# GpSimd clears first and selects behind the normalisation; a seventh bias slab, later coefficients and weights

## What was changed

GpSimd clears the selections' memory and the slabs' unused columns at its start, before it waits for the identity, and builds the selections once the normalisation is done. In the second attention its first cut also comes behind the normalisation. On VectorE the first five coefficient steps move behind the copy to `hT` and two cuts. The ring has seven slabs, of which the last is asked for behind the first stores; the weight pieces are loaded and cut one head later. Two semaphores (of `mu` and `bv`) become one, and the scratch for dynamic DMA is halved.

```diff
-NSLAB = 6
+NSLAB = 7
-W_AT = (2, 3, 4, 5, 7, 8, 9, 10)
+W_AT = (3, 4, 5, 6, 8, 9, 10, 11)
-CUT_AT = (4, 5, 6, 7, 9, 10, 11, 12)
+CUT_AT = (5, 6, 7, 8, 10, 11, 12, 13)
...
     def pool_selections(self, pool):
-        pool.memset(self.k.sel_flat, 0.0).then_inc(self.sel_done, 1)
         pool.wait_ge(self.sel_done, 1)
...
                     sp.wait_ge(ext_stored, 32)
-                    for d in range(NSLAB):
+                    for d in range(NSLAB - 1):
                         load_slab(d)
                     for u in (KC + 1, 1):
                         store_parts(u)
                     store_neg(0)
+                    load_slab(NSLAB - 1)
...
                     dve.memset(k.v32[:, :, :, 0:1], 1.0).then_inc(k.v_ones, 1)
+                dve.wait_ge(turned, (layer + 1) * KC)
+                dve.tensor_copy(hT[:, 1, :], mbank[0][:, 1, :]).then_inc(turn_taken, 1)
+                pr.cut_unit(dve, layer, KC)
+                if biased:
+                    pr.cut_unit(dve, layer, 0)
                 if biased:
                     th, wr, wi = (k.const[:, C_QUANTUM + n * FT:C_QUANTUM + (n + 1) * FT] for n in range(3))
                     then(dve.tensor_scalar(tcount[:, 0, :], th, 1.0 / TWO_PI, None, ALU.mult))
...
-                dve.wait_ge(turned, (layer + 1) * KC)
-                dve.tensor_copy(hT[:, 1, :], mbank[0][:, 1, :]).then_inc(turn_taken, 1)
-                pr.cut_unit(dve, layer, KC)
-                if biased:
-                    pr.cut_unit(dve, layer, 0)
-                if biased:
                     then(dve.tensor_scalar(half[:, 0, :], rem[:, 2, :], 1.0 / TWO_PI, None, ALU.mult))
...
                 if biased:
                     pool.memset(k.ones[:, :], 1.0).then_inc(ones_done, 1)
+                    pool.memset(k.sel_flat, 0.0).then_inc(pr.sel_done, 1)
+                    pool.memset(slabh[:, :, SLAB_USED:SLAB], 0.0).then_inc(keys_done, 1)
                     pool.wait_ge(ident_in, 16)
...
                     pool.wait_ge(ones_done, 5)
+                    pool.wait_ge(normed, (norm0 + 1) * NT)
                     pr.pool_selections(pool)
-                    pool.memset(slabh[:, :, SLAB_USED:SLAB], 0.0).then_inc(keys_done, 1)
                 else:
+                    pool.wait_ge(normed, (norm0 + 1) * NT)
                     pr.cut_unit(pool, layer, 1)
-
-                    pool.wait_ge(normed, (norm0 + 1) * NT)
```

More of the change, by code:

```diff
@@ L396, in attention_layer @@
         x_in, ctx_in, w0_in = [s(f"x{i}") for i in range(2)], s("ctx"), [s(f"w{n}") for n in range(3)]
-        const_in, ident_in, keys_in, mu_in, ones_done, keys_done, stats, bias_scaled, bv_added = map(
-            s, ("const", "ident", "keysin", "mu", "ones", "keys", "stats", "biasscaled", "bvadded"))
+        const_in, ident_in, keys_in, ones_done, keys_done, stats, bias_scaled, bv_added = map(
+            s, ("const", "ident", "keysin", "ones", "keys", "stats", "biasscaled", "bvadded"))
         ext_cut, ext_stored = map(s, ("extcut", "extstored"))
@@ L557, in _ @@
                         if c == 5:
-                            sp.dma_start(mu[:, :, :], a["L1_ffn_mu"]).then_inc(mu_in, 16)
-                            sp.dma_start(k.bv[0:1, :], a["bv"]).then_inc(k.bv_in, 16)
+                            sp.dma_start(mu[:, :, :], a["L1_ffn_mu"]).then_inc(k.mu_bv_in, 16)
+                            sp.dma_start(k.bv[0:1, :], a["bv"]).then_inc(k.mu_bv_in, 16)
                         if c == 2:
@@ L981, in _ @@
                 if biased:
-                    dve.wait_ge(mu_in, 16)
+                    dve.wait_ge(k.mu_bv_in, 32)
                     dve.wait_ge(k.w_low, 2 * WP)
@@ L1136, in _ @@
                         pe.wait_ge(mixed, f - HB + 1)
-                        pe.wait_ge(k.bv_in, 16)
+                        pe.wait_ge(k.mu_bv_in, 32)
                         for t in range(2 * (f - FT), 2 * (f - FT) + 2):
@@ L1626, in flamingo_kernel @@
         k.turned, k.turn_taken = k.sem("at_turned"), k.sem("at_turntaken")
-        k.mu_taken, k.mu_root, k.bv_in = map(k.sem, ("mu_taken", "mu_root", "bv_in"))
+        k.mu_taken, k.mu_root, k.mu_bv_in = map(k.sem, ("mu_taken", "mu_root", "mu_bv_in"))
         k.vectors_in, k.w1_in, k.w_high, k.w_low, k.gate_done, k.bias_gated, k.v_ones, k.bo_added, k.added = map(
@@ L1695 @@
     maps = [lay_out(inputs, core) for core in range(NCORES)]
-    nc = bacc.Bacc("TRN2", target_bir_lowering=False, num_devices=NCORES, dynamic_dma_scratch_size=4096)
+    nc = bacc.Bacc("TRN2", target_bir_lowering=False, num_devices=NCORES, dynamic_dma_scratch_size=2048)
     build_program(nc, {name: v.shape for name, v in maps[0].items()})
```

## The computation

```python
x = x + tanh(g_xattn[0]) * L0_xattn(_layernorm(x), ctx, ctx, ...)   # adds rel_emb[h, i - j + 124 clipped] to the scores
x = x + tanh(g_ffn[0])   * L0_ffn(_layernorm(x), ...)               # "quantum" feed-forward:
#     q = hidden + (cos(th)*wr + sin(th)*wi) * wi * sin(th + 0.1*hidden) * 0.1;  relu(q) @ W2 + b2
x = x + tanh(g_xattn[1]) * L1_xattn(_layernorm(x), ctx, ...)        # no position term, output projection
x = x + tanh(g_ffn[1])   * L1_ffn(_layernorm(x), ...)               # soft mixture of 16 experts
```

## Where the time went without the edit

| what | us |
|---|---|
| time, median of 3 runs | 318.37 |
| the profiled execution's own time | 315.67 |
| its span on the slowest core (core 6; cores 299.7 to 313.9) | 313.9 |
| TensorE busy | 269.6 (86%) |
| VectorE busy | 216.7 (69%) |
| ScalarE busy | 164.1 (52%) |
| GpSimd busy | 145.5 (46%) |
| stretch 66 to 86 us: TensorE busy, matmuls, granted clock | 16.05 of 20, 126, 0.85 |
| stretch 106 to 126 us: TensorE busy, matmuls, granted clock | 20.00 of 20, 216, 1.00 |

### One profiled run, no edit

The page is one execution under the profiler, slowest core; times in us unless marked ns, Lnnn a source line. Parts: engine busy times, 40 slices in busy tenths (PEclk is TensorE's granted clock), DMA queues, the critical chain, the costliest instruction groups (busy, mean ns, idle before and its releaser), DMA issues. The chain is left out here.

```text
span 313.9 us, 5467 instructions; the slowest of 8 cores (299.7 to 313.9 us)
## 1 busy us (share of the span) xinstructions
PE 269.6 (86%) x2002; PEld 174.2 (55%) x2002; DVE 216.7 (69%) x435; ACT 164.1 (52%) x325; POOL 145.5 (46%) x191
## 2 busy tenths in 40 slices
PE   0459779997799999978889989779999998999895
PEld 0224344464466667646576833225777775647595
DVE  3946856653668889984999955897777749574203
ACT  3206746655346667737775453336777766333510
POOL 0922524644199979704634776046474746100000
PEclk9968999999679999999999999966999978999978
DMA  6699427299445461102500036340000000500000
GB/s 137 176 133 252 166 59 145 50 129 225 108 121 144 136 183 34 35 0 72 129 2 0 2 110 157 123 112 3 5 1 3 3 1 3 208 13 0 0 2 33
DMA packets 18039, 25.22 MB, mean 80 GB/s; under 512 B 1847, under 2 KB 13148, under 8 KB 17884
## 3 DMA queue, kind: packets, MB, share of 16 engines
q1 hardware_dynamic: 17724, 24.77, 31.5%
q10 hardware_dynamic: 288, 0.10, 0.1%
HBM read 20.12 MB, written 4.69 MB: 79 GB/s over the span
## 5 line engine op out<-in xcount | busy, mean ns | idle before, releaser
L746 ACT ACTIVATE prob<-a_sb 128x512 f32<-128x512 f32 x128 | 75.6, 597 | 49.2 <-PE a_sb L601 27.6
L1051 POOL TENSOR_TENSOR remn<-prob 128x512 f16<-128x512 f32 x52 | 58.1, 1123 | 47.8 <-ACT prob L746 47.7
L594 PE MATMUL a_sb<-qs,ks 98*128 98x512 bf16 x128 | 52.6, 412 | 3.5 <-DMA qs<-a_negT 1.8
L851 DVE CUSTOM_DVE_ANT_0 a_mb<-a_mb,a_slabh 128x512 f32<-128x512 f32 x64 | 42.8, 713 | 12.0 <-issue 11.9
L579 PE MATMUL a_mb<-ks,qs 96*128 96x512 bf16 x128 | 41.7, 410 | 7.2 <-DVE a_mx L851 3.1
L856 DVE TENSOR_REDUCE a_mx<-a_mb 128x2 f32<-128x1024 f32 x32 | 38.5, 1220 | 11.7 <-PE a_mb L579 11.6
L875 DVE TENSOR_TENSOR remn<-prob 128x512 f16<-128x512 f32 x44 | 41.6, 965 | 4.6 <-ACT prob L746 4.6
L629 PE MATMUL a_ob<-v,prob 128*128 128x49 bf16 x384 | 33.9, 190 | 2.5 <-DVE remn L875 2.5
L599 PE MATMUL a_sb<-a_slabh,anti 128*128 128x256 f32 (+1 forms) x64 | 36.0, 563 | 0.0
L625 PEld LDWEIGHTS a_ob<-v,prob 128*128 128x128 f32 x256 | 35.2, 201 | 0.6
L629 PEld LDWEIGHTS a_ob<-v,prob 128*128 128x128 bf16 x384 | 29.0, 101 | 9.2 <-DVE remn L875 3.0
(11 more groups left out here) (243 smaller groups left out, 494.3 us busy)
## 6 DMA issues: line engine op xcount, KB each, us to landing
a_slabh<-bias_high SPq DMA_DIRECT2D x16, 320.0 KB, 5.6
a_slabl<-bias_low SPq DMA_DIRECT2D x16, 160.0 KB, 8.1
a_work<-in_L_ffn_W SPq DMA_DIRECT2D x8, 256.0 KB, 5.8
wt<-in_L_w SPq DMA_DIRECT2D x7, 256.0 KB, 6.1
key_stacks<-part SPq DMA_DIRECT2D x3, 384.0 KB, 2.5
qs<-query_stacks SPq DMA_DIRECT2D x2, 576.0 KB, 6.5
ks<-key_stacks SPq DMA_DIRECT2D x2, 576.0 KB, 7.3
qs<-in_L_ffn_w SPq DMA_DIRECT2D x1, 1024.0 KB
```

What stands on the lines that cost most here:

```text
L594: mm = pe.matmul(sbank[n % 2][:, :], k.ks[0:KALL, d, kt * P:kt * P + P], k.qs[0:KALL, d, :], start=True, stop=True)
L746: act.activation(prob[:, d % 2, kt, :], sbank[n % 2][:, :], ACT.Exp).then_inc(exp_done, 1)
L851: ins = dve.tensor_tensor_reduce(out=mbank[step % 2][:, m, :], in0=mbank[step % 2][:, m, :], in1=back, scale=1.0, scalar=LOWEST, op0=ALU.a ...
L1051: pool.tensor_tensor(remn[:, c % 2, kt, :], prob[:, c % 2, kt, :], high[:, c % 2, kt, 1::2], ALU.subtract).then_inc(lo_pool, 1)
```

## On the chip

Change in run time: -3.7%.

The kernel after takes 305.62 and 306.05 us against 317.03 to 318.37 before: ratio 0.9632, 95% interval 0.9576 to 0.9688, which is 306.1 us on the median of 317.76.

What follows compares the result with a forecast made beforehand. Bounds: a serial chain at the head from normalisation through transposes to projections, and bias slabs' arrival in heads 2 to 4 of the first attention. 5 + 6 + 1 = 12 us off 318.4 gives 306 us, range 299 to 313.

Steps and rivals of the forecast that it cites:

- First attention: Heads 2 to 4: a seventh buffer and later weights cut VectorE's slab waits of 3.52 and 5.31 us; 6 us gained.
- The share of two thirds: First attention: two thirds of VectorE's slab waits count as gain, as TensorE was busy 16 of 20 us; 6 us.
- Head: Kernel start: normalisation ends about 1.9 us earlier, the copy feeding the projections gains 4.8 us more; net 5 us.
- 1.5 to 2 us back: Head: loss from five coefficient steps between second cut and first maxima, some waiting for GpSimd's cuts; 1.5 to 2 us.
- Second attention: Its start: normalisation ran beside a GpSimd cut, which moves behind it; 1 us gained.
- The way to no gain: Delayed coefficients eat the head's gain and slabs stall one head later; about 316 us; chance of within 2% 0.17.

## Afterwards

### Why the prediction was right, and where its steps were wrong

The forecast was 306 us, from 5 us at the head, 6 us in the first attention and 1 us in the second. The time is 305.6 to 306.1 us (ratio 0.9632), 11.7 us less. That the sum came out is in part luck. Between the slowest cores of the traced executions the three steps gave 4.30, 7.83 and -0.22 us, and 1.78 us were lost in a stretch that the sum left out. One step has the wrong sign, one came near for a wrong reason, and a term was too small.

The main cause of the gain is that the bias slabs arrive in time, by the seventh buffer together with the weights one head later. With these alone, and all engine orders as before, the kernel took 308.7 to 309.0 us (beside it the kernel before took 312.6 to 314.2), and its median core 302.4 us. The median core of the kernel before is at 307.2, with the engine orders alone it stayed at 307.5, and with the whole change it is 301.4. Of the two the buffer counts for more: without it, and the rest of the change kept, the median core is at 304.9, and without the later weights at 302.8. The engine orders pay only on top of the slabs: then no core has a late head, and the cores at 305.8 to 307.2 us go. How the 11.7 us divide is not known more closely, since the kernel before took 312.6 to 318.4 us on different occasions. The joined semaphores and the smaller scratch were not tested by themselves.

- First attention (VectorE waits for slabs, and two thirds of that are counted: 6 us): that the slabs were late and that the seventh buffer cures it is right. With six slabs the cores waited 9.9 to 14.4 us for them, with the whole change 0 to 2.6, and with seven slabs and the weights at their old heads 0 to 2.5; with six slabs and the later weights the waits stayed at 11.5 to 12.7. The share of two thirds is wrong, and the row that it goes by holds only 3.95 us of idle time of TensorE. On the slowest core TensorE lost 3.25 us more to idle time than in the kernel after. The rest of the 7.83 us, 4.58, is TensorE's clock: behind a 10 us stretch in which it was busy for 6.54 us, the granted clock was 0.51 for the next 10 us, and the same 739 matmuls took 80.59 us instead of 76.01. The prediction had no clock in it, so that 6 us lies near 7.83 is luck. On three cores of the kernel before VectorE waited 11.7 to 13.1 us and the granted clock stayed at 1.00, and their attention took 79.1 to 80.2 us where the slowest core took 85.5. The medians of eight cores went from 81.3 to 77.4.
- That the weights belong to this step was only touched on. With seven slabs and the weights at their old heads no core waited over 2.5 us for slabs, yet three of six cores took 81.5 to 84.9 us instead of 78.3 to 78.6; on the two slowest of these TensorE waited 3.0 and 3.4 us for a 4 KB store in the crowded queue.
- Head (VectorE is held by GpSimd, and the copy stands behind a held step: 5 us net): shown. The slowest core's copy starts at 12.79 us instead of 18.76, and its first exponential comes 4.30 us earlier. But the rows were those of the slowest core, and the step took them for the kernel: on three of eight cores VectorE's tiles were through before GpSimd began to clear, no step was held for longer than 1.9 us, and the first exponential came at 38.8 to 39.4 us. Those cores lost 2 to 3 us by the change; all now lie at 41.3 to 42.7. The gain at the head is that no core is late any more. It counts only when the slabs keep up: with the engine orders alone the waits for slabs were 12.7 to 16.3 us.
- Of that step the term "1.5 to 2 us back" for the coefficients behind the cuts was too small. They run from 21.40 to 24.47 us, and from the copy to the first exponential the median core took 29.8 us where before it took 27.1. With the five steps put back in front and the rest of the change kept, the kernel took 302.7 and 303.5 us, its median core 297.9 instead of 301.4, and the first exponential came at 37.3 to 39.3. Once GpSimd clears early and selects after the normalisation, the steps in front are not held: the two with one input start before it selects. So moving GpSimd's work makes the head faster, and moving the coefficients as well made it slower. With GpSimd's old order and the coefficients behind the copy, the copy started at 11.2 to 13.9 us and the kernel took 307.2 to 309.8 us: each of the two moves ends the long hold, but the first is the cheaper.
- Second attention (the cut moves behind the normalisation: 1 us): wrong in sign. The two steps did shrink (0.75 to 0.17, and 1.57 to 0.73 us), but ScalarE's half of the tiles takes 1.09 us as before, so the projection starts only 0.44 us earlier. And GpSimd's own work then lies beside VectorE's cut of the query parts, whose last two steps take 0.78 and 1.04 us instead of 0.43 and 0.69, and the first scores come 0.23 us later. With the slabs and weights alone, where GpSimd's cut is in its old place, the way from this normalisation to the first exponential took 20.95 to 21.16 us, with the whole change 21.20 to 21.24.
- Not in the sum: the last weight piece is cut beside a division of the attention (1.50 us instead of 0.41), and the feed-forward part starts 1.7 us later on the slowest core. Only 0.7 of that can be the weights'; 1.0 is a wait between the two parts of the program that was 0.33 us on the slowest core before and 1.36 after, and 0.33 to 1.37 over the cores of either kernel. With the weights back at their old heads the way to the second normalisation is about 1 us shorter.
- The way to no gain (the slabs stall one head later) did not come about: with the whole change the longest wait left, at the eighth head, is 2.2 us. With six slabs, the weights at their old heads and the new engine orders the waits for slabs did eat the head's gain.

That TensorE's lost clock follows from its idle stretch is read from the windows of several cores, and no run changed it by itself.

### What to carry to other kernels

When one engine's work is moved because it blocks another, look at all cores before sizing it: where two engines race for the first start, the slowest core's rows show one outcome of the race, and part of the gain is the spread between cores. Try the mover alone first, since a second move made against the same hold may only cost. An earlier head gives nothing if the next stage waits for a queue, and a short wait of TensorE for that queue can cost its length twice, when the clock falls behind it: here 3.25 us of idle time came with 4.58 us of slower matmuls. So an engine's waits are not to be counted as time: 11.7 to 13.1 us of them cost some cores 2 to 3 us.

### What the runs showed of the hardware

- A VectorE step of 128x8 with one SBUF input, whose like took 0.17 us right behind it, took 5.99 us in the kernel before: it ended only with GpSimd's run of twelve selections and a clearing, back to back, not with the first of these. Beside such selections, steps with two SBUF inputs took 0.17 to 0.30 us with the coefficients put back in front, and a copy out of PSUM its usual 0.69 us; in the kernel after, a step with two SBUF inputs took 1.01 us beside GpSimd's cut. The Trainium skill, SBUF — State Buffer, section "SBUF: two separate sides", says that a VectorE step in one of its two-port modes, or one with two SBUF inputs against a GpSimd step that reads SBUF, and a GpSimd step share a port pair: whichever starts first has it for the whole instruction, and the other fully blocks. The step of 1.01 us agrees, and so do the 2.57 us of two one-input tiles beside a clearing of 2.04 us, with GpSimd's old order, if they ran in a two-port mode, which no run here shows. The 5.99 us are longer than any one GpSimd instruction there. And beside the selections, which read SBUF and of which each takes 0.6 to 0.9 us, the steps with two inputs were not blocked for a whole instruction. Why the one-input step found no turn in between stays open.
- With the slabs and weights alone changed, a 4 KB store issued at 59.65 us on one core, behind slabs and ahead of more, let TensorE start only at 66.12.
- On that core TensorE was busy for 6.87 of 10 us, and the granted clock was 0.79 in that stretch and 0.70 in the next; the attention took 85.06 us where the seven other cores of the same execution took 77.2.
